# Joint attention scores computed a second time, keys by queries, with the row minimum folded in

### What is the reference?

```
x  = concat(image (8,36,192), text (8,128,192))        # N = 164 tokens, 8 batch elements
h  = layernorm(x)
q, k, v = h @ Wq.T, h @ Wk.T, h @ Wv.T                  # 12 heads of 16
a  = softmax(q @ k.T / 4) @ v                           # all 164 x 164, no mask
x1 = layernorm(x + a @ Wo.T + bo)
out = x1 + MLP(x1)                                      # 192 -> 768 -> 192, gelu
```

### What was edited?

The minima go into `jlow` (SBUF, zero but for one column in each strip of 32), which TensorE transposes to a row beside the queries (`j_turn_lowest`, six transposes an element). One VectorE instruction (`j_queries_with_lowest`) adds it to the queries as a 17th row; the keys get a 17th row from the bias of their copy, for which their weights are padded to 32 columns a head. TensorE then computes the scores again with keys on the partitions (`j_turned_scores`), the minimum already subtracted, and ScalarE writes exp straight into `jpT`, one instruction a bank. The transposes of the probabilities and the copies of them, on both engines, are gone. Both halves of the minima are taken before the second pass begins, and the orders of TensorE, ScalarE and VectorE in the joint block are rearranged around that: the MLP inputs are transposed (`j_mlp_in`) ahead of the next key projection in `j_odd`, the norm is taken between minima, and the last text step's MLP moves ahead of batch element 0's exponentials.

```diff
+        jqa = [p_[:].rearrange("p r t -> p (r t)")[:, 0:JR * N] for p_ in pT[0:2]]
+        jlow = [p_[:].rearrange("p r t -> p (r t)")[0:NH, 0:JR * 128].rearrange("p (l c) -> p l c", l=JR) for p_ in ps[0:2]]
...
 # ScalarE
             def j_prob(b, *tiles):
                 for i in tiles:
-                    r = i % 4
-                    act.wait_ge(j_max, nth(b, i))
-                    if b or i >= 4:
-                        act.wait_ge(j_pT_ps, nth(b, i) - 4)
-                    for l in range(JR):
-                        m = a.activation(jps[r][:, l, :], bank[r][0:NH, l * N:(l + 1) * N], ACT.Exp, bias=jmx[:, i, l:l + 1], scale=-1.0)
-                    m.then_inc(j_prob_s, 1)
-
-            def j_prob_T(b, *tiles):
...
-                    a.activation(to, bank[r][0:NH, 0:JR * N].rearrange("p (l k t) -> p l k t", l=JR, k=2), ACT.Copy).then_inc(j_pT, 1)
+                    act.wait_ge(j_turned, half_of(b, half))
+                    if b:
+                        act.wait_ge(j_pv, b)
+                    a.activation(jpT[:, half, JR * r:JR * r + JR, :], bank[r][0:NH, 0:JR * N].rearrange("p (l t) -> p l t", l=JR),
+                                 ACT.Exp, scale=-1.0).then_inc(j_prob_s, 1)
...
 # VectorE
-            def j_largest(b, *tiles):
+            def j_lowest(b, *tiles):
...
+                    v.tensor_reduce(jlow[half][:, :, STRIP * r + HD], s_, AX_X, ALU.min).then_inc(j_max, 1)
+
+            def j_queries_with_lowest(b):
+                dve.wait_ge(j_low_ps, b + 1)
...
+                v.scalar_tensor_tensor(jqa[b % 2], jqv[b // 2 % 2][:, b % 2, :], sel[:, 0:1], bank[0][:, 0:JR * N], ALU.mult, ALU.add).then_inc(j_qa, 1)
...
 # TensorE
-            def j_transpose_probs(b, *tiles):
-                for i in tiles:
-                    r = i % 4
-                    pe.wait_ge(j_prob_s, nth(b, i))
-                    for l in range(JR):
-                        for k in range(2):
-                            m = t.transpose(bank[r][0:NH, (2 * l + k) * NH:(2 * l + k + 1) * NH], jps[r][:, l, k * NH:(k + 1) * NH], ident[0:NH, 0:NH])
-                    m.then_inc(j_pT_ps, 1)
+            def j_turn_lowest(b):
+                pe.wait_ge(j_max, nth(b, JT - 1))
+                for l in range(JR):
+                    for half in range(2):
+                        lo = l * N + half * NH
+                        m = t.transpose(bank[0][:, lo:lo + NH], jlow[half][:, l, :], ident[0:NH, 0:NH])
+                m.then_inc(j_low_ps, 1)
+
+            def j_turned_scores(b, half):
+                p, u = b // 2, b % 2
+                if half:
+                    pe.wait_ge(j_prob_s, nth(b, 3))
+                else:
+                    pe.wait_ge(j_qa, b + 1)
+                for l in range(JR):
+                    for r in range(R):
+                        rows_ = slice(STRIP * r, STRIP * r + HD + 1)
+                        i = t.matmul(bank[r][0:NH, l * N:(l + 1) * N], jk[p % 2][rows_, u, l * N + half * NH:l * N + (half + 1) * NH],
+                                     jqa[b % 2][rows_, l * N:(l + 1) * N], start=True, stop=True)
+                i.then_inc(j_turned, 1)
...
             def j_odd(p):
...
                 j_weigh(b - 1)
+                j_mlp_in(q)
+                if n:
+                    j_project(n, 0, 5, True)
+                j_scores(b, 1)
                 j_mlp_up(q, 0)
                 j_mlp_up(q, 1)
-                j_transpose_probs(b, 0, 1)
+                j_turn_lowest(b)
+                if n:
+                    pe.wait_ge(j_k, 2 * n + 1)
                 j_mlp_up(q, 2)
-                j_transpose_probs(b, 2, 3)
                 pe.wait_ge(j_ot, b)
                 j_mlp_up(q, 3)
-                j_scores(b, 1)
                 if n:
                     pe.wait_ge(j_gelu, 4 * q + 1)
...
                     j_turn_values(n, 2, 6)
-                    j_transpose_probs(b, 6, 7)
-                    j_mlp_down(q, 0)
+                j_turned_scores(b, 0)
+                pe.wait_ge(j_gelu, 4 * q + 3)
+                if n:
+                    j_project(n, 1, 5, True)
...
+                j_turned_scores(b, 1)
+                if n:
+                    j_mlp_down(q, 0)
```

More of the change, by code:

```diff
@@ L232, in image_in @@
         def image_in(q):
-            return bank[(6, 4, 3)[q]][0:IP, 0:D]
+            return bank[(4, 4, 3)[q]][0:IP, 0:D]
         LAST = PAIRS - 1
@@ L294, in program, with half_of @@
         j_qv_ps, j_qv, j_k_ps, j_k, j_v_ps, j_va = (sem(f"j_{n}") for n in ("qv_ps", "qv", "k_ps", "k", "v_ps", "values"))
-        j_score, j_max, j_prob_s, j_pT_ps, j_pT, j_pv = (sem(f"j_{n}") for n in ("score", "max", "prob", "pT_ps", "pT", "pv"))
-        j_pT_dve = sem("j_pT_by_vector")
+        j_score, j_max, j_low_ps, j_qa, j_turned, j_prob_s, j_pv = (sem(f"j_{n}") for n in (
+            "score", "lowest", "lowest_turned", "queries_with_lowest", "turned_score", "prob", "pv"))
+        j_zero = sem("j_lowest_zeroed")
         def nth(b, i):
             return JT * b + i + 1
[L303 to L310, removed]
+        def half_of(b, h):
+            return 2 * b + h + 1
         j_ot, j_ob, j_rden, j_att, j_aT_ps, j_aT, j_wo_ps = (sem(f"j_{n}") for n in ("ot", "ob", "rden", "att", "aT_ps", "aT", "wo_ps"))
@@ L382, in _ @@
                 loaded(name, 0)
-            sp.dma_start(jwqkv[:], a_["jwqkv"]).then_inc(s_jw, 16)
+            for k in range(KT):
+                sp.dma_start(jwk[:, k, :, 0, :], a_["jwqkv"][:, k, D:2 * D].rearrange("p (h d) -> p h d", h=H)).then_inc(s_jw, 16)
             for dst, name in ((jwo, "jwo"), (jw1, "jw1")):
@@ L496, in _ @@
             step(STEPS - 1, last=True)
+            pool.wait_ge(s_pT_ps, group(STEPS - 1, 1))
+            for t_ in jlow:
+                i = g.memset(t_, 0.0)
+            i.then_inc(j_zero, 1)
             def x_rstd(n):
@@ L676, in j_keys @@
                 if n >= 2 and half == 0:
-                    act.wait_ge(j_score, 4 * n - 4)
+                    act.wait_ge(j_turned, 4 * n - 4)
                 a.activation(jk[n % 2].rearrange("p u (t c) -> p u t c", c=H)[:, :, :, JC * half:JC * half + JC],
-                             bank[at][:, 0:JR * N].rearrange("p (u t c) -> p u t c", u=2, c=JC), ACT.Copy, scale=-SCALE).then_inc(j_k, 1)
+                             bank[at][:, 0:JR * N].rearrange("p (u t c) -> p u t c", u=2, c=JC), ACT.Identity,
+                             bias=low_rows[:, 0:1], scale=-SCALE).then_inc(j_k, 1)
             def j_values(n, third_, at):
@@ L747, in j_even @@
                 n = p + 1 if p < LAST else None
-                j_prob(b, 0)
                 j_weighed(b - 1)
-                j_prob(b, 1, 2, 3)
-                j_prob_T(b, 0, 1)
+                if n:
+                    j_queries_and_values(n, 0, 7)
+                j_prob(b, 0, 1)
                 j_transposed_attention(p - 1)
-                j_prob(b, 4, 5, 6)
+                j_prob(b, 2, 3)
                 if n:
-                    j_queries_and_values(n, 0, 4)
-                j_prob(b, 7)
-                j_prob_T(b, 4, 5)
+                    j_queries_and_values(n, 1, 4)
+                j_prob(b, 4, 5, 6, 7)
                 if n:
-                    j_queries_and_values(n, 1, 5)
+                    j_values(n, 0, 5)
+                    j_values(n, 1, 4)
             def j_odd(p):
@@ L771, in j_odd @@
                 if n:
[L772 to L780, removed]
                     j_values(n, 2, 6)
+                j_prob(b, 0, 1, 2, 3)
+                if n:
+                    j_keys(n, 1, 5)
+                    j_prob(b, 4, 5, 6, 7)
                 else:
-                    j_prob(b, 4, 5, 6)
+                    j_prob(b, 4, 5)
                     j_last_transposed_attention(0)
-                    j_prob(b, 7)
-                    j_prob_T(b, 4, 5, 6, 7)
+                    j_prob(b, 6, 7)
             j_queries_and_values(0, 0, 2)
@@ L819, in _ @@
             a.activation(table[:, 0:1], ones_row[0:1, 0:1], ACT.Exp)
+            j_prob(0, 0, 1, 2, 3)
+            j_queries_and_values(1, 0, 7)
+            j_prob(0, 4, 5, 6, 7)
+            j_queries_and_values(1, 1, 5)
+            j_weighed(0)
+            j_keys(1, 0, 7)
+            j_keys(1, 1, 5)
+            j_values(1, 0, 6)
+            j_values(1, 1, 7)
+            j_values(1, 2, 6)
+            j_prob(1, 0, 1, 2, 3)
             j_prob(1, 4, 5, 6, 7)
-            j_prob_T(1, 4, 5, 6, 7)
             for p in range(1, PAIRS):
@@ L850, in _ @@
             v.memset(jmv[:], 1.0)
+            v.memset(jwk[:, :, :, 1, :], 0.0)
             for t_ in (hT, aT, jaT, jx1T):
@@ L1083, in _ @@
             step(STEPS - 1, False, last=True)
-            def j_largest(b, *tiles):
-                for i in tiles:
[L1087 to L1096, removed]
-                    r, half = i % 4, i // 4
-                    to = jpT[:, :, JR * r:JR * r + JR, half * NH:(half + 1) * NH].rearrange("p k l t -> p l k t")
```

(214 more changed lines are left out.)

83 lines of the change are left out of this document (24 added, 59 removed).

### Where does the old version spend its time?

How to read it: one execution, slowest core, us unless ns; L and a number is a source line. 1 busy time by engine, 2 the same in 40 slices (tenths; PEclk the granted TensorE clock), 3 DMA queues, 4 the chain that set the end, 5 groups by cost and what they waited for, 6 DMA issues and landing times. The chain is left out here.

```text
span 587.7 us, 16846 instructions
## 1 busy us (share of the span) xinstructions
PE 556.7 (95%) x6399; PEld 479.5 (82%) x6399; DVE 364.7 (62%) x926; ACT 375.3 (64%) x825; POOL 176.4 (30%) x237
## 2 busy tenths in 40 slices
PE   6889999999999999999999999889989999998997
PEld 6778889889879888888888888676868888887886
DVE  6748678668668667677686686744346546446431
ACT  1357775775875876776866866634776675764841
POOL 5724335334444443453443443311000000000000
PEclk9999999999999999999999999999988999998999
DMA  6960020011120011111001100000000000000000
GB/s 113 261 143 2 2 21 10 0 34 36 54 20 10 0 30 40 54 11 19 0 29 41 54 0 2 1 4 2 4 1 3 2 3 19 3 3 18 2 15 21
DMA packets 41038, 15.99 MB, mean 27 GB/s; under 512 B 28299, under 2 KB 40033, under 8 KB 40994
## 3 DMA queue, kind: packets, MB, share of 16 engines
q1 hardware_dynamic: 40610, 14.58, 11.0%
q0 software_dynamic: 384, 0.79, 0.7%
HBM read 14.35 MB, written 1.01 MB: 26 GB/s over the span
## 5 line engine op out<-in xcount | busy, mean ns | idle before, releaser
L443 POOL TENSOR_TENSOR ps<-ps,mx 128x512 f32<-128x512 f32 x96 | 100.2, 1044 | 145.6 <-DVE mx L906 145.4
L903 DVE TENSOR_TENSOR ps<-banks_s,mask 128x512 f32<-128x512 f32 x96 | 65.5, 682 | 39.2 <-PE banks_s L1359 39.2
L695 ACT ACTIVATE ps<-banks_s,jmx 82x164 f32<-82x164 f32 x192 | 58.2, 397 | 35.3 <-DVE jmx L1091 35.3
L595 ACT ACTIVATE pT<-banks_s 128x512 f32<-128x512 f32 x96 | 51.4, 585 | 39.7 <-PE banks_s L1368 39.6
L589 ACT ACTIVATE ps<-ps 128x512 f32<-128x512 f32 x96 | 59.4, 630 | 23.7 <-POOL ps L443 23.7
L1470 PE MATMUL banks_m<-w,f 128*128 128x192 f32 x384 | 68.9, 330 | 0.1
L906 DVE TENSOR_REDUCE mx<-ps 128x4 f32<-128x512 f32 x96 | 65.9, 686 | 3.3
L1470 PEld LDWEIGHTS banks_m<-w,f 128*128 128x128 f32 x384 | 61.6, 190 | 5.0 <-issue 5.0
L1091 DVE TENSOR_REDUCE jmx<-banks_s 82x3 f32<-82x492 f32 x64 | 38.4, 659 | 34.3 <-PE banks_s L1589 34.3
L1368 PE MATMUL banks_s<-ident,ps 128*128 128x128 f32 x384 | 50.2, 273 | 1.5 <-ACT ps L589 1.5
L1368 PEld LDWEIGHTS banks_s<-ident,ps 128*128 128x128 f32 x384 | 44.1, 140 | 4.7 <-ACT ps L589 2.3
(11 more groups left out here) (225 smaller groups left out, 1078.8 us busy)
## 6 DMA issues: line engine op xcount, KB each, us to landing
w<-in_w SPq DMA_DIRECT2D x4, 576.0 KB, 4.2
ln<-in_ln SPq DMA_DIRECT2D x8, 192.0 KB, 3.0
w<-in_w SPq DMA_DIRECT2D x4, 288.0 KB, 3.0
w<-in_w SPq DMA_DIRECT2D x12, 96.0 KB, 2.8
jw<-in_jw SPq DMA_DIRECT2D x2, 576.0 KB
hid<-in_patches SPq DMA_DIRECT2D x1, 864.0 KB
out<-jout SPq DMA_DIRECT2D x8, 96.0 KB
wqk<-in_wqkv SPq DMA_DIRECT2D x8, 72.0 KB
```

The source lines that it names most:

```text
L443: g.tensor_tensor(ps[i][:], ps[i][:], m, ALU.subtract).then_inc(s_centred, 1)
L595: a.activation(pT[i][:].rearrange("p r t -> p (r t)"), turned_bank(i), ACT.Copy).then_inc(s_pT, 1)
L695: m = a.activation(jps[r][:, l, :], bank[r][0:NH, l * N:(l + 1) * N], ACT.Exp, bias=jmx[:, i, l:l + 1], scale=-1.0)
L903: v.tensor_tensor(ps[i][:].rearrange("p (u j) t -> p u j t", u=2), score_bank(i).rearrange("p (u j t) -> p u j t", u=2, j=2), m, ALU.add). ...
```

### How fast was the old version?

| | before |
|---|---|
| time, median of 3 runs | 594.4 us (591.28 to 594.8) |
| time of the profiled execution / its span | 590.61 us / 587.7 us |
| TensorE (PE) busy | 556.7 us, 95% |
| VectorE (DVE) busy | 364.7 us, 62% |
| ScalarE (ACT) busy | 375.3 us, 64% |
| granted TensorE clock, mean | 0.991 |

### Did it help?

Faster: a run takes 1.1% less time than it did.

| | before | after |
|---|---|---|
| time, median of 20 runs each | 594.73 us | 587.97 us (583.83 to 597.51) |
| ratio, with 95% interval | | 0.9894 (0.9865 to 0.9923), about 6.3 us less (the medians lie 6.8 us apart) |
| profiled execution: time / span | 590.61 / 587.7 us | 593.94 / 592.1 us |
| granted TensorE clock, mean | 0.991 | 0.974 |
| TensorE, VectorE, ScalarE busy | 556.7, 364.7, 375.3 us | 559.2, 356.1, 331.8 us |

The profiled execution of the changed kernel is one of its slower ones: its runs span 582.0 us at a granted clock of 0.991 up to 595.7 us at 0.966.

What follows compares the result with a forecast made beforehand. The prediction took TensorE to bound the joint block. From 594.4 us it subtracted 11.5 us of net TensorE work and added 3 us of waits, giving 586 us, between 579 and 592.

Steps and rivals of the forecast that it cites:

- The net of the work: Joint block, TensorE: 33.5 us of transposes removed, 17.2 us of second scores and 4 to 6 us of transposed minima added; 11.5 us less.
- the key projections: Joint block, TensorE: they keep their count and moving columns, so they were given no extra time.
- Its rates: TensorE costs assumed: 12.9 us for 288 score records, 87 to 130 ns for each transpose of minima.
- The waits grew as said: TensorE's waits ahead of the scores in the joint block: expected to grow from 4.8 to about 8 us.
- The four waits that were expected behind gelu and its table load: Where four exponentials stand behind gelu and its table load on ScalarE: most of the growth in waits was expected there.
- PE's own work is about 18 us an element: TensorE's work per element after the change, against a serial chain of some 16 us, which fits with little slack.
- give back 3 us: Waits ahead of the scores on the chain through banks 0 to 3: their growth returns 3 us of the gain.
- bad case: Each element waits 2.5 us more on the chain, idle TensorE loses clock: about 603 us; slower by over 1% had 0.10.
- TensorE is bound, so what counts is its own work: Joint block, 400 to 587 us: TensorE busy 172.9 of 187 us, so its own work was taken to set the time.

### Why was the prediction right?

It gave 586 us, between 579 and 592, and most likely over 1% faster; measured were 587.97 us, ratio 0.9894 (0.9865 to 0.9923), so 0.8 to 1.4% faster.

**The main cause is less TensorE work in a block that TensorE bounds.** TensorE's time is its work and its waits, and the waits didn't shrink: it was idle for 31.0 us of the span before and 32.4 and 32.9 us in two executions after. Over one pair of elements in which both kernels had full clock, TensorE was busy 40.20 us where it had been 41.93, idle 2.0 us where it had been 1.0, and the pair took 42.20 us instead of 42.94. What added work costs here was measured as well: with the product of probabilities and values computed twice (16.4 us more work), the changed kernel took 603.69 us instead of 587.97.

**The net of the work (11.5 us less) was right in kind and too large.** Counted by instructions, the traces show 33.7 us of transposes taken away, and 17.3 us of second scores, 4.9 to 5.4 us of transposed minima and 0.7 us for the wider key weights added (these cost 15.1 us before and 15.8 at full clock after): net about 10.6 us less. The prediction gave the key projections nothing, because count and moving columns stay; they are the 0.7 us. Its rates held: 45 ns a record for scores with 17 rows as with 16, 102 to 112 ns for a transpose of minima. But in the pair at full clock the engine's busy time as a whole fell by 1.7 us, where the same count gives 2.6. An estimate for four such pairs is 7 us of work and 3 us of time. So the sum came within 2 us partly by luck: the rest of the gain, about half, lies outside such pairs, most of it at the start of the joint block (64.45 us before at a clock of 0.95, 57.65 us with the change and its waits filled at 1.00), where the order of work was changed too and which the prediction didn't treat by itself. How much of it is the order was not measured.

**The waits grew as said, from 4.8 to 8 us.** The trace shows 8.8 us ahead of the two passes and the transposes of minima. The four waits that were expected behind gelu and its table load are there and make 4.0 us (1.43, 1.00, 1.00 and 0.58). One as long as the first lies elsewhere (1.39 us), at the end of element 6, in the last pair, which has no next pair to project: there TensorE has 0.87 us of work against four exponentials, 2.0 us. "PE's own work is about 18 us an element" was low: it is 20.1 us in the pair at full clock.

**The term "give back 3 us" was a little small: these waits grew by 4.0 us.** Counted by instructions, 10.6 less 4.0 is 6.6 us, beside 6.3 measured. The clock isn't what took the difference, as the gain is about 6 us at equal clock too. But it is a larger matter than the prediction made of it, which kept it for its bad case (603 us). It is a part of the usual one: the same program spans 579.4 us at a granted clock of 1.000 and 591.2 at 0.974. With idle transposes put into three waits and nothing else changed it took 581.01 us, 7 us less than the 587.97 of the change. The page "TensorE: Matmul & The Clock Gate" of the Trainium skill says in Part 1 that the gate follows how busy TensorE has recently been and passes half of the clock when it is idle. This trace agrees on the level, 0.51 granted for 21 us, but TensorE was not idle: in the stretch before it was busy 4.45 of 7 us with no wait over 1.4 us, and during the 21 us it was busy throughout. The same page's Terms put the penalty at the throttled time times the share withheld; that would be an estimate of 15 us for 31 us at 0.51. The trace of the filled kernel is 12.0 us shorter (579.2 against 591.2), somewhat less, and the measurement decides.

**The bad case (each element 2.5 us more on the serial chain of scores, minima and exponentials, 603 us) did not come.** Another wait can bring the same: with the MLP inputs transposed late, as the kernel before did, TensorE waited 10.1 us for the norm and the kernel took 608.28 us, slower than before by 2.9% (2.0 to 3.9%). So the new order is a condition of the gain, though not shown to be its source.

**"TensorE is bound, so what counts is its own work" holds only where its work isn't filler.** In the kernel before, leaving out half of the transposes (16.8 us of work) brought 7.5 us at equal clock, in one execution each, and no gain on the median of four widely spread times (597.33 against 594.76 us). And with TensorE's work unchanged, exponentials over half of the columns took the changed kernel to 576.3 us, so what TensorE waits for counts beside its work. The change touches that too: ScalarE has one exponential of 573 ns a bank instead of three of 396 and loses its copies (43.5 us less busy), while the second pass puts more steps in series. Since the waits grew on balance, this is not where the gain came from; how much more they would have grown without it was not measured.

### What carries over to other kernels?

Where one engine is 95% busy, removing work from it pays in full only if no wait takes its place; list the waits first, and move other work into them with the same edit. Read the granted clock beside every busy share: a wait of a little over a microsecond may cost several times its length behind it, and idle transposes in that wait are a cheap test of it. Compare two kernels over a stretch in which both had full clock. Recomputing a small product in the other orientation can be cheaper than transposing its result (17.3 + 5 us of TensorE time, counted by instructions, against 33.7 us here), and saves the copies out of PSUM as well.

### What did the runs show of the hardware?

Short waits were enough to lose the clock, and not always: 1.16 and 1.39 us within 6 us led to 21 us at half clock in one execution, and another execution of the same program kept the clock at 1.000 throughout. The spans of this one kernel go from 579.4 us at a clock of 1.000 to 595.7 us at 0.966. Putting useless work into such waits made it faster (581.01 against 587.97 us). Taking work out went with a lower clock: with half of the transposes left out of the kernel before, three of four executions had 0.949 to 0.965, where it had 0.977 to 0.997, and its times ran from 584.17 to 604.87 us; whether it is slower on the whole these four don't settle.
